# Second attention: in the three opening turns, the next rows' normalisation and modulation move ahead of the bias sums and of GpSimd's rotations

### What is the reference?

```python
h = _layernorm(x) * (1 + ca) + sa          # "normalise", then "modulate"
q = (h @ Wq + bq)                          # bias sum of the queries
kv = (h @ Wkv + bkv)                       # bias sums of keys and values
q, k = apply_rope(q, pos), apply_rope(k, pos)   # x * cos + rotate_half(x) * sin
...                                        # windowed softmax with 16 meta keys
x = x + ga * (y @ Wo + bo)
```

### What was edited?

In turns without s, VectorE joins and takes statistics of row tile y first, and normalises it ahead of the bias sums of tile p; GpSimd modulates it ahead of the rotations of tile p. In all other turns the order is as before.

```diff
+                def modulate(y):
+                    pool.wait_ge(xhat, y + 1)
+                    st.did(mul(h, h, mod[:, 1, 1]))
+                    st.settle()
+                    nc.gpsimd.tensor_tensor(h, h, mod[:, 1, 0], ALU.add).then_inc(h_done, 1)
...
                         nc.gpsimd.tensor_tensor(r1[:, 1:2], st1[:, 7:8], neg_half[:], ALU.pow).then_inc(rstd, 1)
+                    if s is None and y is not None:
+                        modulate(y)
                     if p is not None:
                         pool.wait_ge(rope_in[p % 2], 16 * (p // 2 + 1))
...
-                    if y is not None:
-                        pool.wait_ge(xhat, y + 1)
-                        st.did(mul(h, h, mod[:, 1, 1]))
-                        st.settle()
-                        nc.gpsimd.tensor_tensor(h, h, mod[:, 1, 0], ALU.add).then_inc(h_done, 1)
+                    if s is not None and y is not None:
+                        modulate(y)
...
+                def normalise(y):
+                    dve.wait_ge(rstd, y + 1)
+                    dve.wait_ge(stats, y + 1)
+                    if y:
+                        dve.wait_ge(hT_mm, y)
+                    nc.vector.tensor_scalar(h, x_res[:, y], st1[:, 6:7], r1[:, 1:2], ALU.subtract, ALU.mult).then_inc(xhat, 1)
...
+                    if s is None and y is not None:
+                        join_rows(y)
+                        statistics(y)
                     if f == 0:
                         meta_values()
...
-                    if y is not None:
+                    if s is not None and y is not None:
                         join_rows(y)
                         statistics(y)
+                    if s is None and y is not None:
+                        normalise(y)
                     if p is not None:
                         dve.wait_ge(q_mm, p + 1)
...
-                    if y is not None:
-                        dve.wait_ge(rstd, y + 1)
-                        dve.wait_ge(stats, y + 1)
-                        if y:
-                            dve.wait_ge(hT_mm, y)
-                        nc.vector.tensor_scalar(h, x_res[:, y], st1[:, 6:7], r1[:, 1:2], ALU.subtract, ALU.mult).then_inc(xhat, 1)
+                    if s is not None and y is not None:
+                        normalise(y)
```

### What did one profiled run look like?

How to read it: one execution, slowest core, us unless ns; L and a number is a source line. 1 busy time by engine, 2 the same in 40 slices (tenths; PEclk the granted TensorE clock), 3 DMA queues, 4 the chain that set the end, 5 groups by cost and what they waited for, 6 DMA issues and landing times. The chain is left out here.

```text
span 2148.9 us, 38660 instructions
## 1 busy us (share of the span) xinstructions
PE 1997.5 (93%) x11187; PEld 1312.9 (61%) x11189; DVE 1003.2 (47%) x3238; ACT 742.4 (35%) x1747; POOL 733.3 (34%) x668
## 2 busy tenths in 40 slices
PE   7898867999999999999998489999889999999998
PEld 4666544555555555555554256666558878788786
DVE  3577667333566222222222366676544443443432
ACT  1233226222222222222222167777743322232222
POOL 1344300455555555555554454544401011011000
PEclk9999889999999999999999689999999999999999
DMA  9113441798878788888887210100011221121220
GB/s 331 46 65 105 156 145 59 182 232 199 195 175 214 178 200 217 204 224 195 213 221 160 78 40 26 34 4 4 31 50 59 69 75 63 59 78 59 78 69 20
DMA packets 107160, 258.55 MB, mean 120 GB/s; under 512 B 25520, under 2 KB 29232, under 8 KB 106928
## 3 DMA queue, kind: packets, MB, share of 16 engines
q1 hardware_dynamic: 64496, 160.69, 23.0%
q0 software_dynamic: 35552, 88.63, 20.3%
q10 hardware_dynamic: 7008, 7.87, 1.1%
HBM read 196.55 MB, written 59.54 MB: 119 GB/s over the span
## 5 line engine op out<-in xcount | busy, mean ns | idle before, releaser
L1269 PE MATMUL bank<-arena 128*128 x1272 | 440.0, 489 | 1.7 <-ACT arena L1310 0.9
L1222 POOL DMA_INDIRECT x_sum<-route,arena x158 | 254.5, 1611 | 183.6 <-DVE route L1386 146.6
L1269 PEld LDWEIGHTS bank<-arena 128*128 128x128 f32 x1272 | 229.8, 191 | 132.9 <-issue 7.0
L1286 PE MATMUL bank<-arena 96*128 x632 | 298.7, 595 | 3.1 <-issue 2.7
L1233 POOL DMA_INDIRECT arena<-h_moe,arena x158 | 156.1, 988 | 221.6 <-DVE arena L1380 214.7
L1373 DVE SCALAR_TENSOR_TENSOR arena<-arena,bank 128x192 f32<-128x192 f32 x159 | 66.0, 415 | 304.8 <-ACT arena L1305 304.8
L2038 PE MATMUL bank<-x_hi,w_hi 128*128 128x512 f32 x512 | 201.4, 393 | 6.0 <-DVE x_lo L2167 6.0
L2038 PE MATMUL bank<-x_lo,w_hi 128*128 128x512 f32 x512 | 203.2, 397 | 0.0
L2038 PE MATMUL bank<-x_hi,w_lo 128*128 128x512 f32 x512 | 202.1, 395 | 0.0
L1305 ACT ACTIVATE arena<-bank 128x192 f32<-128x192 f32 x159 | 52.8, 332 | 359.2 <-PE bank L1269 359.2
L1286 PEld LDWEIGHTS bank<-arena 96*128 96x128 f32 x632 | 107.3, 190 | 82.1 <-issue 81.8
(11 more groups left out here) (345 smaller groups left out, 3492.9 us busy)
## 6 DMA issues: line engine op xcount, KB each, us to landing
arena<-in_moe_up SPq DMA_DIRECT2D x64, 768.0 KB, 6.1
ffn_arena<-in_ffn_up SPq DMA_DIRECT2D x61, 512.0 KB, 3.3
arena<-in_moe_down SPq DMA_DIRECT2D x64, 384.0 KB, 7.5
arena<-in_L_wmod SPq DMA_DIRECT2D x12, 1024.0 KB, 6.6
x_sum<-route SPq DMA_DIRECT2D x18, 256.0 KB, 3.1
x_res<-in_L_attn_x SPq DMA_DIRECT2D x1, 4096.0 KB, 25.8
h_moe<-arena SPq DMA_DIRECT2D x16, 256.0 KB, 2.1
x_sum<-x_res SPq DMA_DIRECT2D x16, 256.0 KB, 2.5
```

Source lines behind the costliest of these rows:

```text
L1222: nc.gpsimd.indirect_dma_start(out=x_sum[b], out_offset=bass.IndirectOffsetOnAxis(ap=st_dst[:, b], axis=0), in_=y[:, b], in_offset=None, c ...
L1269: mm = nc.tensor.matmul(psum[2 + b][:, 0:2 * FI], xgT[:, b, k], up_ring[:, bass.ds((e % RING) * UPW + k * 2 * FI, 2 * FI)], start=(k == 0) ...
L1286: mm = nc.tensor.matmul(psum[6 + b][:], hiddenT[:, b, n], down_ring[:, bass.ds((e % RING) * DOWNW + n * C, C)], start=(n == 0), stop=(n == 1))
```

### What were the times without the change?

| | |
|---|---|
| median of 3 runs | 2155.86 us |
| lowest, highest | 2152.45, 2158.63 us |
| the profiled execution's own time | 2150.72 us |
| span of the profiled execution | 2148.9 us |
| TensorE matmul busy | 1997.5 us (93%) |
| VectorE busy | 1003.2 us (47%) |
| GpSimd busy | 733.3 us (34%) |

### What was predicted before the run?

In the second attention's three filling turns, the chain from rotation through modulation to Q product was taken as the limit, not TensorE; 7.2 + 0.8, about 8 us less, gave 2147.9 us, between 2143 and 2153.

### Faster or slower?

Change in run time: -0.48%.

| | before | after |
|---|---|---|
| median of 7 runs | 2155.86 us | 2144.03 us |
| lowest, highest | 2152.45, 2165.34 us | 2142.40, 2149.39 us |
| ratio after to before | | 0.9952, 95% interval 0.9934 to 0.9970 |
| the profiled execution's own time | 2150.72 us | 2142.40 us |
| span of the profiled execution | 2148.9 us | 2140.6 us |

The kernel became faster by 11.8 us by the medians; the ratio of 0.9952 is 10.3 us of 2155.86, its interval 6.5 to 14.2 us. In the new file the lines are shifted: the transposes of h are L1691 (L1686 before), the rotated queries' L1698 (L1693), the Q products L1717 (L1712), the KV products L1726 (L1721), the modulation's last sum L1555 (L1577).

What follows compares the result with a forecast made beforehand.

Steps and rivals of the forecast that it cites:

- 0.8 from TensorE's clock: Second Q product at 3.60 us instead of 5.85 if shorter idle time keeps the clock up; a third of 2.25 us counted.
- Step 1: Second opening turn: row 1's transposes wait only for row 0's value sum; second Q product near 1214 instead of 1218.07, about 4 us.
- Step 2: Third opening turn: row 2's modulation (2.65 us) and h transposes (0.66 us) already done before the third Q product, about 3.2 us more.
- The way in which the forecast might have ended on the other side: Later turns: four or five Q products at 5.85 instead of 3.60 us take back 10 us, ending about 2158 us; slower 0.04.

Runs made afterwards that it cites:

- 5 and 3 idle products: Kernel before, order unchanged, plus unread matmuls in TensorE's idle time, 5 ahead of the second transposes of h, 3 ahead of the third: 2149.57 us, ratio 0.9967.

### Why was the prediction right, and where a size was off?

The forecast was 8 us less, 2147.9 us between 2143 and 2153, and 2144.03 was measured: the direction and the range held, with a gain larger than the likeliest one. The main cause is the one forecast. In the second attention's opening turns TensorE waited, twice, for a modulation that GpSimd did behind its rotation; done ahead, while TensorE forms the Q product, it costs nothing. The forecast had 7.2 us from that and 0.8 from TensorE's clock; the profiles show 7.24 and 4.23, so the surplus is the clock's. From the first KV product to the fifth Q product the profile shows 53.15 us instead of 64.62, and nothing behind gives it back: turns take 20.95 us in both, and the feed-forward part 558 us.

Step 1, the second Q product about 4 us earlier, because the transposes then wait only for the value sum and the rotation: right, 3.98 us. About 0.7 of these are the clock's too: from the start of the queries' transposes to the second Q product it took 1.72 us before and 1.00 after, and 0.95 with the old order and idle products in TensorE's waits. What releases them is as forecast too, VectorE's bias sum for the transposes of h, and then the rotation for those of the queries.

Step 2, about 3.2 us more in the third turn, for the modulation and the transposes that no longer stand between the rotation and the Q product: right. From the second Q product to the third it took 15.16 us before and 9.75 after; of the 5.41 us, 2.15 are the shorter second Q product, and 3.26 are left. The new order for row tile 1 alone shortened the stretch from the first KV product to the fifth Q product by 6.65 us, that for row tile 2 alone by 4.27; together this is 10.92 of the 11.47 us, so the two waits add.

```profile
1215.49:1222.00 6.51, 6.51 (x15) 3.87 (x16) 2.80 (x9) 1.17 (x2) 2.02 (x5) 0.51 0.29 91
...
1231.90:1236.00 4.10, 4.05 (x12) 2.11 (x13) 2.05 (x7) 3.33 (x6) 1.66 (x5) 0.59 0.28 74
...
1248.10:1252.00 3.90, 3.90 (x18) 3.29 (x15) 3.65 (x16) 2.78 (x9) 0.00 (x0) 0.50 0.41 129
...
1256.00:1271.00 15.00, 12.93 (x103) 8.14 (x99) 10.50 (x35) 9.54 (x32) 9.49 (x11) 0.77 0.12 39
```

```profile
core 0: us, PE busy (x) PEld busy (x) DVE busy (x) ACT busy (x) POOL busy (x), PEclk, DMA share, GB/s
...
1213.91:1222.00 8.09, 5.94 (x21) 3.10 (x22) 4.17 (x11) 1.17 (x2) 6.94 (x10) 1.00 0.24 73
1222.00:1226.00 4.00, 3.16 (x24) 2.28 (x23) 1.19 (x5) 0.70 (x2) 3.84 (x5) 1.00 0.00 0
1226.00:1238.00 12.00, 8.88 (x48) 4.51 (x47) 10.34 (x41) 8.75 (x28) 8.42 (x11) 1.00 0.14 50
1238.00:1242.50 4.50, 3.55 (x20) 2.88 (x21) 3.27 (x18) 3.65 (x12) 1.75 (x5) 0.62 0.12 23
...
1255.00:1262.00 7.00, 6.33 (x57) 3.77 (x56) 3.00 (x9) 3.77 (x14) 2.13 (x3) 0.57 0.27 84
```

Before, TensorE was idle from 1210.30 to 1215.49 us, and the stretch behind it has 0.51: 1.2 GHz nearly throughout. After, the waits there are 0.80 and 1.37 us, and from 1213.91 to 1238.00 the clock is 1.00. The Trainium skill, "TensorE: Matmul & The Clock Gate", section "What's actually happening", says that the slow clock is the default state and activity releases it. The run with 5 and 3 idle products agrees: it adds nothing but activity to the kernel before, and the stretch behind the wait has a granted clock of 1.00 instead of 0.51.

The way in which the forecast might have ended on the other side, Q products of later turns left at half clock by the new spacing, did not come true for the Q products: the second to fifth all ran in 3.60 to 3.70 us. Half clock still occurs, at 0.62 from 1238.00 to 1242.50 us and 0.57 from 1255.00 to 1262.00, where the kernel before had 0.50 from 1248.10 to 1252.00 and 0.77 from 1256.00 to 1271.00.

Two halves of the change were tried by themselves. With GpSimd in the old order and VectorE in the new one, the kernel took 0.9990 of the time before (0.9976 to 1.0003), with waits of 5.36 and 3.01 us. With GpSimd in the new order and VectorE in the old one it took 0.9984 (0.9970 to 0.9999): the transposes of h came early, but the rotation stood behind normalisation and modulation, and TensorE waited 3.62 us for that in its place. From the first KV product to the fifth Q product the first of them gained nothing (65.88 us instead of 64.62) and the second 1.8 us of 11.5. So neither half explains the gain: GpSimd can modulate early for nothing only because VectorE has normalised before the bias sum.

### What carries over to other kernels?

In the opening turns of a software pipeline, look for work on an in-order engine that depends only on earlier data and yet stands behind work for the current tile: moved forward on every engine that it passes through, it fills idle time. Here the move on GpSimd alone traded one wait for another, and the move on VectorE alone left both waits. When a change takes TensorE's idle time away, read the length of the products behind the wait as well as the wait, since here the shorter products were at least 4.2 of 11.5 us. And count from an event inside the stage, because the stage ahead differed by 2.8 us from one profile to the next.

### What did the hardware show besides?

The same first Q product, with nothing changed ahead of it, took 5.18 to 6.74 us in the eight profiles. TensorE had stood idle for 26 to 27 us before it, and the length goes with the granted clock within it: 0.71 in the product of 5.18 us, 0.65 in that of 5.61, 0.54 in that of 6.74. The section "What's actually happening" of the Trainium skill's "TensorE: Matmul & The Clock Gate" calls the number of slow products run-variable. These eight lengths agree. Single profiles of such openings are therefore sure only to one or two microseconds.

VectorE's join of two halves of x in the timeline of the kernel after, with GpSimd idle and within a product of GpSimd:

```profile
1197.14 0.69 DVE L1826 TENSOR_TENSOR x_res<-x_res,route 128x512 f32<-128x512 f32 x1 [7.01 <-DMA route<-x_sum]
...
1213.69 1.05 DVE L1826 TENSOR_TENSOR x_res<-x_res,route 128x512 f32<-128x512 f32 x1
```

It took 0.69 us for the first row tile, and 1.05 for the third, which now falls into GpSimd's rotation; GpSimd's sum in that rotation, at 1214.27, took 1.59 us, and 1.26 with the third tile's work put back to its old place on both engines. The second tile's join, at 1200.12, began 0.17 us ahead of a GpSimd product and took 0.68; there the GpSimd product took 1.63 us, where the next one like it, at 1205.19, took 1.26. The Trainium skill, "GPSIMD Engine Reference", section "1. Specifications", says that GpSimd shares its interfaces to on-chip memory with VectorE, with contention for VectorE's instructions with two such inputs. The join has two, and these rows agree. It costs the change about 0.3 us on the path, since the second Q product now waits for that rotation: it starts 5.79 us after the first KV product, and 5.48 with the third tile's work put back.
